# Attention in a fused two-layer kernel: values stationary and exponentials streaming in four column tiles, one bank for all row maxima

## The diff under test

The values of a head (32 columns: 16 values, a column of ones, and what follows) become the stationary operand and the exponentials stream through. The four graphs of a group use four column tiles of 32, whose outputs lie on four strips of 32 partitions of one bank, `ring` 2. ScalarE copies that bank (128 x 128) to `headT`, and TensorE turns it back with a transpose into `heads`, from where VectorE divides as before. `ring` 2 is no longer free for maxima, so all of them are imaged in `small`, one ahead of the full image and one behind it. Shown are the parts on the engines' work; the rest declares `headT`, `STRIP = P // Q` and two semaphores.

```diff
@@ -868,12 +870,11 @@
                         pe.wait_ge(c_consts, LATE)
                     if not early(G, 1):
                         pe.wait_ge(a_m, G.g)
-                elif h == 1:
                     if not early(G, 4):
                         pe.wait_ge(gates[0]["ranked"], G.g - 3)
                 else:
-                    pe.wait_ge(a_rowmax, H * G.g + h - 1)
-                bank = (ring[:, 2, :], small[:, :])[h % 2]
+                    pe.wait_ge(a_rowmax, H * G.g + h)
+                bank = small[:, :]
                 pe.matmul(bank, sel[0:KP, H + h, :], s_parts[0:KP, G.b, :], start=True, stop=False)
                 pe.matmul(bank, identb[:, :], mask[:, G.b].rearrange("p q n -> p (q n)"),
                           start=False, stop=True).then_inc(a_maximg, 1)
...
@@ -911,16 +912,26 @@
 
             def attend_head(G, h):
 
+
+
                 pe.wait_ge(p_exp, H * G.g + h + 1)
                 if h == 0:
                     pe.wait_ge(a_wh, G.g + 1)
-                    if not early(G, 1):
-                        pe.wait_ge(f_divided, 2 * G.g)
+                if not (h == 0 and early(G, 1)):
+                    pe.wait_ge(p_headT, H * G.g + h)
                 for q in range(Q):
-                    c, v = (q % 2) * HQ + h * (HD + 1), (q * H + h) * (HD + 1)
-                    ins = pe.matmul(heads[:, q // 2, c:c + P], probs[:, h % 2, q * P:(q + 1) * P],
-                                    values_all[:, G.b, v:v + P], start=True, stop=True, skip_group_check=True)
+                    v = (q * H + h) * (HD + 1)
+                    ins = pe.matmul(ring[q * STRIP:(q + 1) * STRIP, 2, 0:P], values_all[:, G.b, v:v + STRIP],
+                                    probs[:, h % 2, q * P:(q + 1) * P], start=True, stop=True)
                 ins.then_inc(p_heads, 1)
+
+            def turn_head(G, h):
+
+                pe.wait_ge(p_headT, H * G.g + h + 1)
+                if h == 0 and not early(G, 1):
+                    pe.wait_ge(f_divided, 2 * G.g)
+                pe.transpose(heads[:, h // 4, h % 4 * P:(h % 4 + 1) * P], headT[:, h % 2, :], ident[:, :]).then_inc(
+                    p_turned, 1)
 
             def transpose_yg(G, k):
                 gs = gates[k]
...
@@ -969,18 +980,24 @@
                             image(A, h + 1)
                     elif M:
                         image(M, 0)
+                    if M and 1 <= h <= H // 2:
+                        max_image(M, 2 * h - 2)
                     if A:
                         full_image(A, h)
+                    if M and 1 <= h <= H // 2:
+                        max_image(M, 2 * h - 1)
                     if h == 0:
                         if F:
                             attend_head(F, H - 1)
+                            turn_head(F, H - 2)
                     elif A:
                         attend_head(A, h - 1)
+                        if h > 1:
+                            turn_head(A, h - 2)
                     if S and h == 0:
                         transpose_yg(S, 0)
-                    if M and 1 <= h <= H // 2:
-                        max_image(M, 2 * h - 2)
-                        max_image(M, 2 * h - 1)
+                    if F and h == 0:
+                        turn_head(F, H - 1)
                     if S and h == 2:
                         logits(S, 0)
                     if h == 3 and A and isinstance(A.g, int) and A.g == NG - 1:
...
@@ -988,13 +1005,13 @@
                     if M and h == 5:
                         pe.wait_ge(a_rowmax, H * (M.g + 1))
                         for q in range(Q):
-                            ins = pe.transpose(ring[0:H, 2, q * P:(q + 1) * P], rowmax[:, q, :], ident[:, :])
+                            ins = pe.transpose(small[0:H, q * P:(q + 1) * P], rowmax[:, q, :], ident[:, :])
                         ins.then_inc(a_maxT, 1)
                     if G:
                         {4: transpose_x, 5: scores, 6: product}.get(h, lambda G: None)(G)
                     if S and h == 6:
                         if M:
-                            pe.wait_ge(a_rowmax, H * (M.g + 1))
+                            pe.wait_ge(a_m, M.g + 1)
                         ranks(S, 0)
 
             def count(k):
...
@@ -1022,7 +1039,9 @@
 
                 if s == 0:
                     attend_head(G15, H - 1)
+                    turn_head(G15, H - 2)
                     transpose_yg(G14, 0)
+                    turn_head(G15, H - 1)
                 if s == 1:
                     logits(G14, 0)
                 if s == 4:
...
@@ -1302,6 +1321,13 @@
                     act.wait_ge(p_heads, H * G.g + h - 1)
                 act.activation(probs[:, h % 2, :], ring[:, h % 2, :], ACT.Exp).then_inc(p_exp, 1)
 
+            def copy_head(G, h):
+
+                act.wait_ge(p_heads, H * G.g + h + 1)
+                if not (h < 2 and early(G, 1)):
+                    act.wait_ge(p_turned, H * G.g + h - 1)
+                act.copy(headT[:, h % 2, :], ring[:, 2, 0:P]).then_inc(p_headT, 1)
+
             def work(G, M, A, F, S):
                 for h in range(H):
                     if h < H - 1:
...
@@ -1311,6 +1337,11 @@
                         relu_image(M, 0)
                     if A:
                         exp_image(A, h)
+                    if h == 0:
+                        if F:
+                            copy_head(F, H - 1)
+                    elif A:
+                        copy_head(A, h - 1)
                     if h == 1:
                         if S:
                             copy_ygT(S, 0)
...
@@ -1350,6 +1381,7 @@
 
 
                 if s == 0:
+                    copy_head(G15, H - 1)
                     copy_ygT(G14, 0)
                 if s == 2:
                     normal_h(G15)
...
@@ -1593,15 +1625,14 @@
             def maxima_rows(G):
                 ch = Chain(dve, v_chain, 1, G.g)
                 dve.wait_ge(a_maxT, G.g + 1)
-                ch.step(dve.tensor_tensor(top[:, :], score_rows[G.b][0:H, :], ring[0:H, 2, :], ALU.add))
+                ch.step(dve.tensor_tensor(top[:, :], score_rows[G.b][0:H, :], small[0:H, :], ALU.add))
                 dve.scalar_tensor_tensor(s_parts[32 * PARTS:KM, G.b, :], top[:, :], 1.0 / SLOPE, top[:, :], ALU.mult,
                                          ALU.max).then_inc(a_m, 1)
                 ch.end()
 
             def divide(G):
-                dve.wait_ge(p_heads, H * (G.g + 1))
-                view = heads[:, :, :].rearrange("p a (b c) -> p (a b) c", b=2)[:, :, 0:H * (HD + 1)].rearrange(
-                    "p q (h d) -> p q h d", d=HD + 1)
+                dve.wait_ge(p_turned, H * (G.g + 1))
+                view = heads[:, :, :].rearrange("p a (h q d) -> p q (a h) d", q=Q, d=STRIP)
                 dve.reciprocal(rden[:, :, :], view[:, :, :, HD]).then_inc(f_divided, 1)
                 dve.wait_ge(f_divided, 2 * G.g + 1)
                 dve.tensor_tensor(hn[:, :, :].rearrange("p q (h d) -> p q h d", d=HD), view[:, :, :, 0:HD],
...
@@ -1705,7 +1736,7 @@
                     if F and h == 0:
                         divide(F)
                     if M and 1 <= h <= H // 2:
-                        for k, bank in ((2 * h - 2, ring[:, 2, :]), (2 * h - 1, small[:, :])):
+                        for k, bank in ((2 * h - 2, small[:, :]), (2 * h - 1, small[:, :])):
                             dve.wait_ge(a_maximg, H * M.g + k + 1)
                             dve.tensor_reduce(rowmax[:, :, k], bank.rearrange("p (q n) -> p q n", q=Q), AX.X,
                                               ALU.max).then_inc(a_rowmax, 1)
```

More of the change, by code:

```diff
@@ L42 @@
 VQ = Q * H * (HD + 1)
-HQ = QN // 2
+STRIP = P // Q
 SLOPE = 0.2
@@ L196, in two_layers @@
         y, yT = by_graph(one(0)), one(1)
-        values_all = sb("values_all", [P, 2, VQ + P - HD - 1])
+        values_all = sb("values_all", [P, 2, VQ + STRIP - HD - 1])
+        headT = sb("headT", [P, 2, P])
         values = values_all[:, :, 0:VQ].rearrange("p b (q h d) -> p b q h d", q=Q, h=H)
@@ L289, in two_layers @@
         p_img, p_relu, p_full, p_exp, p_heads = (sem(n) for n in ("p_img", "p_relu", "p_full", "p_exp", "p_heads"))
+        p_headT, p_turned = sem("p_headT"), sem("p_turned")
         f_divided, f_norm, f_affine, f_shift, f_var, f_rstd, f_exp, f_y, f_yTp, f_yT, f_lgp = (
```

## The computation

```python
Wh = (x @ W).reshape(Bx, Nx, H, HEAD_DIM)
s1 = jnp.einsum('bnhd,d->bnh', Wh, a1)
s2 = jnp.einsum('bnhd,d->bnh', Wh, a2)
e = s1[:, :, None, :] + s2[:, None, :, :] + edge_emb[edge_types]
e = jnp.where(e > 0, e, 0.2 * e)
e = jnp.where((adj == 0)[..., None], jnp.float32(-1000000000.0), e)
alpha = jax.nn.softmax(e, axis=2)
h = jnp.einsum('bijh,bjhd->bihd', alpha, Wh).reshape(Bx, Nx, OUT_F)
...
hn = (h - mu) * jax.lax.rsqrt(var + LN_EPS) * ln_gamma + ln_beta
return jax.nn.elu(hn)
```

## The kernel as it stood

| | |
|---|---|
| median of 3 | 1494.04 us (1490.57 to 1498.67) |
| profiled execution | 1493.39 us, span 1491.6 us, granted TensorE clock 0.965 of full speed |
| busy over the span | PE 1311.4 us (88%), DVE 995.9 (67%), ACT 799.7 (54%), POOL 750.8 (50%) |
| value products (L921) | from 43.2 to 462.1 us of the span |
| 60 to 330 us, ten steps of attention | PE 247.2 us busy, DVE 202.9, ACT 176.2, POOL 144.3 |
| one steady step, from one division to the next | 227.89 to 254.66 us |

### Its profile

The page is one execution under the profiler, slowest core; times in us unless marked ns, Lnnn a source line. Parts: engine busy times, 40 slices in busy tenths (PEclk is TensorE's granted clock), DMA queues, the critical chain, the costliest instruction groups (busy, mean ns, idle before and its releaser), DMA issues.

```text
span 1491.6 us, 38309 instructions
## 1 busy us (share of the span) xinstructions
PE 1311.4 (88%) x9589; PEld 1055.0 (71%) x9620; DVE 995.9 (67%) x3387; ACT 799.7 (54%) x1891; POOL 750.8 (50%) x924
## 2 busy tenths in 40 slices
PE   4989999999988898999299999999997888999783
PEld 1767777777677787999256666555656888999782
DVE  3568787787876775777357888888875544444565
ACT  2566666666655433444156666556654555555341
POOL 4025656656656676666201444564454666545342
PEclk9999999999997999999699999999998999999997
DMA  4701111111002233332600111111012222223454
GB/s 126 209 15 44 38 36 48 32 37 47 22 21 55 74 89 101 98 93 80 183 15 29 36 49 46 43 41 45 19 51 54 74 70 69 71 67 85 134 163 142
DMA packets 120331, 102.67 MB, mean 69 GB/s; under 512 B 17136, under 2 KB 108816, under 8 KB 120208
## 3 DMA queue, kind: packets, MB, share of 16 engines
q1 hardware_dynamic: 97040, 58.68, 14.3%
q0 software_dynamic: 17968, 38.37, 7.8%
q10 hardware_dynamic: 5200, 4.19, 1.0%
HBM read 56.49 MB, written 44.70 MB: 68 GB/s over the span
## 4 chain that ended last, share of the span: by engine, by line
PE 33%; DVE 11%; issue 6%; DMA 4%; POOL 3%; SPq 3%; DVEq 2%; ACT 2%; POOLq 0%; ACTq 0%
PE ring L1108 8%; PE heads L1119 8%; PE small L1108 2%; DVE xs L1974 2%; PE tp L1098 2%; PE ring L1183 2%; PE ring L1184 2%; DMA wide<-pairs 2%; PE ring L1185 2%; PE small L1178 1%; PE heads L1155 1%; DMA pairs<-wide,x_tile 1%; PE ring L1161 1%; PE heads L1169 1%; PE ring L1164 1%
## 5 line engine op out<-in xcount | busy, mean ns | idle before, releaser
L775 POOL DMA_INDIRECT pairs<-wide,x_tile x288 | 285.0, 990 | 232.9 <-DVE wide L1952 142.5
L732 POOL DMA_INDIRECT rows<-yg,slot_u x256 | 258.3, 1009 | 99.9 <-issue 62.9
L1108 PE MATMUL ring<-wide 128*128 128x128 f32 x1728 | 241.8, 285 | 4.9 <-DVE wide L1925 3.6
L1119 PE MATMUL heads<-w_sb,wide 128*128 x1728 | 244.3, 279 | 0.4 <-DVE wide L1950 0.4
L1108 PEld LDWEIGHTS ring<-wide 128*128 128x128 f32 x1728 | 218.4, 198 | 7.5 <-issue 3.4
L1119 PEld LDWEIGHTS heads<-w_sb,wide 128*128 128x128 f32 x1728 | 220.7, 196 | 0.6 <-issue 0.6
L1925 DVE COPY wide<-w_sb 128x512 f32 x288 | 126.8, 440 | 129.2 <-issue 70.8
L1441 ACT ACTIVATE wide<-ring,c_cols 128x128 f32<-128x128 f32 x432 | 123.0, 369 | 116.2 <-PE ring L1108 116.2
L921 PE MATMUL heads<-values_all,wide 128*128 128x128 f32 x1024 | 143.6, 284 | 0.1
L1098 PE MATMUL tp<-ident,x_tile 128*128 128x128 f32 x288 | 84.7, 294 | 49.7 <-DVE wide L1933 38.1
L921 PEld LDWEIGHTS heads<-values_all,wide 128*128 128x128 f32 x1024 | 126.3, 194 | 0.3 <-issue 0.3
(11 more groups left out here) (255 smaller groups left out, 2778.7 us busy)
## 6 DMA issues: line engine op xcount, KB each, us to landing
x_tile<-rows SPq DMA_DIRECT2D x288, 66.0 KB
wide<-pairs SPq DMA_DIRECT2D x32, 512.0 KB, 4.0
pairs<-wide,x_tile POOLq DMA_INDIRECT x288, 2.4
xs<-in_x_dram SPq DMA_DIRECT2D x16, 256.0 KB, 2.9
adj_in<-in_adj_dram SPq DMA_DIRECT2D x16, 256.0 KB, 3.3
w_sb<-in_L_ffn_w_dram SPq DMA_DIRECT2D x2, 2048.0 KB, 14.4
rows<-yg,slot_u POOLq DMA_INDIRECT x256, 2.3
out_dram<-xs SPq DMA_DIRECT2D x16, 256.0 KB
```

The costliest lines, as they stand in the source:

```text
L732: pool.indirect_dma_start(rows[layer], bass.IndirectOffsetOnAxis(ap=slot_u[:, G.b, q, k:k + 1], axis=0), yg[:, G.b, q, k, :], None).then_i ...
L775: pool.indirect_dma_start(results[k], bass.IndirectOffsetOnAxis(ap=x_tile[:, a.m, D:D + 1].bitcast(U32), axis=0), y_tiles[k][:, a.m, :], N ...
L1108: ins = pe.matmul(bank[:, c * P:(c + 1) * P], w_nows[k][a.m % 4][:, c * P:(c + 1) * P], xT_tiles[k][:, a.m % 4, :], start=True, stop=True)
L1119: ins = pe.matmul(bank, hidTs[k][:, a.m % 4, c * P:(c + 1) * P], w_out[:, bass.ds(e, 1), c, :], start=(c == 0), stop=(c == C - 1))
```

## A guess before measuring

TensorE paced the 26.8 us attention step, VectorE close behind; after the change VectorE would set it. Its added waits, +2.7 us a step or +37 us over some 14 steps, taken at two thirds (+26 us), gave 1520 us, range 1487 to 1540.

## Measured

Slower: a run takes 5.2% more time than it did.

| | before | after |
|---|---|---|
| median | 1492.6 us (4 runs) | 1570.27 us (1567.32 to 1573.02, 4 runs) |
| ratio to before | | 1.0515, 95% interval 1.0496 to 1.0533 |
| span of the profiled execution | 1491.6 us | 1570.4 us |
| busy PE / DVE / ACT | 1311.4 / 995.9 / 799.7 us | 1340.6 / 993.6 / 824.8 us |
| last division of the attention stage starts at | 463.05 us | 544.97 us |

The change made the kernel 5.2% slower. The loss lies in the attention stage: the last division comes 81.9 us later, and behind it the program takes 3.1 us less than before. The twelve steady steps hold 63.5 us of the loss, the steps ahead of them 8.7 us, the last two 9.8 us.

A forecast was written before the change was run, and what follows sets the result against it.

The forecast's parts named there:

- Step 1: Attention stage, TensorE: value products fall from 0.95 to 0.25 us plus 0.15 for the turn, freeing 0.55 us a head.
- Step 2: Attention stage, VectorE: one bank sets paired reductions 0.84 us further apart, four times a step; 1.4 us before the fifth maximum.
- Step 3: End of an attention step: the division waits for the last head's copy and turn, starting 1.7 us later.
- Step 4: Attention step: VectorE's idle time becomes 6.5 us instead of 3.8, so VectorE sets the step, +2.7 us.
- Step 5: Attention stage total: +37 us over some 14 steady steps, cut to two thirds for overlapping waits and ScalarE's queue, +26 us.
- The strongest rival: Attention stage: VectorE's waits merge, half the freed 4.4 us a step comes through over 15 steps, 1461 us; faster 0.2.

## Review

### Why the prediction of 1520 us was too low

**The direction was right.** It said that VectorE would set the step once the maxima had one bank and the division waited for a copy and a turn, and that the time freed on TensorE would not come through. The kernel went from 1492.6 to 1570.27 us (ratio 1.0515, 1.0496 to 1.0533), outside the range of 1487 to 1540 us.

**The main cause** is that VectorE, which had little time to spare, waits longer in every attention step, 7.19 instead of 3.84 us with the clock held, and that TensorE's clock falls to half around its own waits, which is about 30% of the loss in these steps. Twelve steady steps went from 26.98 to 32.27 us each, +5.29 us, of 78.8 us in all. With matmuls that nobody reads put where TensorE waited, the mean clock of the twelve steps was 1.00 and a step of the whole change took 30.71 us. So of the 5.29 us, 3.73 are waits and 1.56 the clock. Over twelve steps that is 44.8 and 18.7 us. Both parts of the change carry the loss about equally: with the single bank for the maxima alone the kernel took 1527.86 us (+33.4 us, one run), with the products in column tiles, copied and turned, alone (with half of the attention's output lost) 1529.09 us (+34.6 us). The bank costs by waits alone, 1.81 us a step at clock 1.00; the products cost 2.85 us a step, of which 2.09 went once the clock was held.

The other 15.3 us lie in the first and last steps of the stage and behind it. How these split between waits and clock was not measured, but the last step before the last division ran at 1.2 GHz throughout. It is shown here before, then after:

```profile
440.03:463.05 23.02, 19.94 (x173) 0.85 0.15 43
```

```profile
518.79:544.97 26.18, 25.04 (x181) 0.50 0.20 54
```

**Step 1, the freed time (about 0.55 us a head): too high, and without effect.** Four products side by side took 0.35 us and the turn 0.17 us, against 0.95 us before, and 0.10 us more passes ahead of the products: about 0.33 us a head is freed. The Trainium skill, TensorE: Matmul & The Clock Gate, section "Why this matters for your kernels", gives 2.38 times for three column tiles of 512 columns. This trace has 0.95 to 0.35 us for four, a factor of 2.7 (before, 128 columns were stationary there). One turn, with the same 128 columns streamed, takes 0.17 us, and four products take 0.35 us, so the tiles seem to overlap.

**Step 2, the waits by one bank (reductions 0.84 us further apart, four times a step, and 1.4 us once): close.** Reductions of a pair start 1.39 to 1.40 us apart at full clock, instead of 0.61: 0.69 us of reduction and 0.70 us of wait. The wait between the fourth and fifth maximum was 1.60 us with the clock held.

**Step 3, the late division (1.7 us): close.** It waits 1.76 to 1.93 us for the last head's turn, which waits for the copy behind ScalarE's norms and exponential.

**Step 4, the sum (VectorE idle 6.5 us a step, +2.7 us): too low by 1.0 us.** With the clock held, VectorE waited 7.19 us of a step instead of 3.84, and that step took 30.54 instead of 26.77 us. The 7.19 us are 3.01 at the pairs, 1.60, 1.93 for the division, and 0.65 in two small waits that the sum left out. The rest of the difference, 0.42 us, is mostly work of VectorE that no longer overlaps its neighbour: its busy time in the step went from 21.09 to 21.43 us.

**Step 5 failed: two thirds of the sum, since "these waits can overlap and ScalarE may clear its queue earlier".** In the whole change they do not overlap. The waits at the maxima were 4.68 us a step with the single bank alone, and 4.61 us in the whole change with the clock held, so the division's wait came on top in full. With two banks the overlap is there: of the 1.77 us for which the division waited, 0.73 us came back at the maxima. That is why the parts cost more together than apart. At clock 1.00 the bank alone adds 1.81 us to a step, the products alone with a filler 0.76 us, both 3.73 us; of the 1.16 us beyond the sum, this accounts for about 0.66 us, and the rest stays open. Nor did ScalarE clear its queue earlier: the division was at least as late as forecast.

**Left out, and the largest miss: the clock.** The forecast put it at nothing. Every duration of the sum was one at 2.4 GHz, since the steady steps before had clock 1.00 throughout, and TensorE's new idle time had no price. But TensorE, relieved of 2.6 us of work, waited 2.02 to 2.42 us for the first reduction, which stands behind the division in VectorE's order. Close to that wait or to a later one, the clock fell in each of the twelve steps. By their mean clocks, the low time is between 3.7 us (a step of 30.62 us at 0.94) and 17 us (34.76 us at 0.75). There an image of a maximum (two matmuls, 0.86 us of TensorE instead of 0.44) and a full image stand on the path on which VectorE waits, 1.13 and 1.44 us where it is 0.70 at full clock. In the twelve steps the mean granted clock was 0.86. The Trainium skill, TensorE: Matmul & The Clock Gate, section "The HAM clock gate", tells of two levels only, with activity releasing the higher one. The trace agrees, with 1.00 and 0.50 and values between only in windows that hold a change of level.

In sum, the forecast was 1.8 us a step (two thirds of 2.7), and 5.29 us were measured. Of the 3.5 us between them the clock is 1.56, the waits missing from the sum 1.0, and the third taken off 0.9. Without that third the forecast would still have been only about 1531 us.

The strongest rival, that half of the freed time comes through (1461 us), had nothing for it: with the products alone and the clock held, a step was still 0.76 us longer than before.

### What to carry to other kernels

Before counting freed time on the busiest engine as a gain, put down for one pipeline step what the second engine waits for in program order; here VectorE waited for only 3.8 of 26.8 us, and the shared bank and the additional copy both turned into more waits for it. Price such waits together, as two of them may hide each other in one schedule (two banks) and add up in another (one bank). Where a change takes work off TensorE and leaves it waiting, look at the granted clock: a part whose waits look harmless at full clock can cost several times as much when it falls, as the products alone did here (2.85 us a step instead of 0.76). To tell the two costs apart, fill TensorE's wait with matmuls that nobody reads and compare steps of the same kernel by their clock.

### What the runs showed of the hardware

- More matmuls made the program faster: 25 unread ones in each of the steady steps of the whole change took the profiled span from 1570.4 to 1556.2 us (medians 1570.27 and 1559.7 us), and 11 a step took the kernel with the products alone from 1529.09 to 1511.09 us.
- The clock's fall doesn't follow from the length of one wait alone. With the bank part alone TensorE waited up to 1.48 us at a stretch in the steady steps and stayed at 1.00. With the products alone it waited 2.60 us in one step (from 123.07 us) and stayed at 1.00, where steps with waits of 2.62 to 2.75 us ran at a mean clock of 0.89. With the whole change and one filler, the clock fell in one step (at about 206.6 us) behind a row that had waited only 0.88 us. The fall also went from one place in the step to another when the first was filled.
- Ahead of products in four column tiles 0.10 us more passed on TensorE than between two other matmuls (0.32 us from 279.12 to 279.44, against 0.22 us for the row above); the reason was not looked for.
- A copy of 128 x 128 values by ScalarE from PSUM took 0.24 to 0.27 us, and 128 of them took 33.3 us of ScalarE's busy time. ScalarE was busy for only half of the span, so the amount mattered less than the place in its queue, ahead of the division.
